# RWKV-7 layers of a vision model: a reordered front of each layer, key norms applied inside the transposed gram, and projections on all 128 rows

**Trace summary.** How to read it: one execution, slowest core, us unless ns; L and a number is a source line. 1 busy time by engine, 2 the same in 40 slices (tenths; PEclk the granted TensorE clock), 3 DMA queues, 4 the chain that set the end, 5 groups by cost and what they waited for, 6 DMA issues and landing times. The chain is left out here.

```text
span 438.8 us, 9057 instructions; the slowest of 8 cores (428.3 to 438.8 us)
## 1 busy us (share of the span) xinstructions
PE 406.1 (93%) x3630; PEld 290.7 (66%) x3630; DVE 202.5 (46%) x681; ACT 158.5 (36%) x442; POOL 67.0 (15%) x112
## 2 busy tenths in 40 slices
PE   6998898788979999999999999999999999999895
PEld 4676675575836676568566756685667766676695
DVE  2051131341025853676357634764375546854451
ACT  1445302235524522362217221722263124522660
POOL 0000005800030500050004100230014000500150
PEclk8799976969988999999999999999998999999999
DMA  7999492000013120404040404040313003000000
GB/s 204 324 339 315 125 316 96 0 1 1 0 19 151 29 110 1 168 1 140 0 169 0 140 0 168 2 139 2 126 43 137 2 21 148 2 2 1 0 1 14
DMA packets 5769, 37.98 MB, mean 87 GB/s; under 512 B 736, under 2 KB 1376, under 8 KB 3680
## 3 DMA queue, kind: packets, MB, share of 16 engines
q1 hardware_dynamic: 5728, 37.40, 25.3%
HBM read 37.27 MB, written 0.13 MB: 85 GB/s over the span
## 5 line engine op out<-in xcount | busy, mean ns | idle before, releaser
L91 PE MATMUL psum<-zeros 128*128 128x512 bf16 (+1 forms) x448 | 123.9, 401 | 2.6 <-POOL zeros L219 1.3
L91 PEld LDWEIGHTS psum<-zeros 128*128 128x128 bf16 x448 | 41.7, 102 | 43.2 <-issue 10.2
L1077 POOL TENSOR_TENSOR ar<-r,shrink 128x128 f32<-128x128 f32 x12 | 6.4, 555 | 177.6 <-ACT shrink L1469 177.6
L1033 ACT ACTIVATE squared<-centred 128x130 f32<-128x130 f32 x24 | 6.1, 303 | 45.9 <-DVE centred L1018 45.9
L1286 PE MATMUL psum<-mix_hidden,late_weights 128*128 128x130 f32 x144 | 17.7, 279 | 0.0
L1501 ACT ACTIVATE mix_rectified<-psum 128x130 f32<-128x130 f32 x36 | 8.1, 277 | 25.1 <-PE psum L1281 25.1
L1286 PEld LDWEIGHTS psum<-mix_hidden,late_weights 128*128 128x128 f32 x144 | 16.5, 190 | 0.7
L1425 DVE TENSOR_TENSOR mix_hidden<-mix_rectified 128x130 f32<-128x130 f32 x36 | 9.0, 291 | 14.4 <-ACT mix_rectified L1501 14.4
L1277 PE MATMUL psum<-xx,late_weights 128*128 128x130 f32 x72 | 12.8, 301 | 2.9 <-DVE xx L1421 2.9
L1277 PEld LDWEIGHTS psum<-xx,late_weights 128*128 128x128 f32 x72 | 9.4, 189 | 7.3 <-DVE xx L1421 5.8
L148 ACT ACT_TABLE_LOAD x7 | 9.0, 1283 | 14.4 <-PEq L428 4.6
(11 more groups left out here) (417 smaller groups left out, 942.9 us busy)
## 6 DMA issues: line engine op xcount, KB each, us to landing
late_weights<-late_dram SPq DMA_DIRECT2D x6, 1797.0 KB, 7.6
early_weights<-early_dram SPq DMA_DIRECT2D x6, 1455.0 KB, 6.5
tok_weights_then_experts<-experts_dram SPq DMA_DIRECT2D x1, 5388.0 KB, 21.3
ffn_weights<-ffn_dram SPq DMA_DIRECT2D x1, 2757.0 KB, 31.5
tok_weights_then_experts<-tok_dram SPq DMA_DIRECT2D x1, 2304.0 KB, 19.9
tok_weights_then_experts<-tok_dram SPq DMA_DIRECT2D x1, 1536.0 KB, 11.1
relu_weights<-relu_dram SPq DMA_DIRECT2D x1, 1059.0 KB, 23.8
moe_weights<-moe_dram SPq DMA_DIRECT2D x1, 931.0 KB, 36.5
```

The costliest lines, as they stand in the source:

```text
L91: pe.matmul(psum[:, bank, 0:columns], zeros[:, 0:128], zeros[:, 0:columns], start=True, stop=True)
L1033: act.activation(sq[:, m], xc[:, m], ACT.Square).then_inc(sm[p + "_squared"], 1)
L1077: gps.tensor_tensor(ar[:, m, :, 1], by_image(r[:, m])[:, :, 1:T], by_image(shrink[:, m])[:, :, 1:T], ALU.mult).then_inc(sm["rk_factors"], 1)
```

**Old kernel.**

- time, median of 3 runs (lowest, highest): 440.09 us (437.83, 440.24)
- time of the profiled execution: 440.62 us
- its span on the slowest core (all cores): 438.8 us (428.3 to 438.8)
- mean granted TensorE clock of the cores: 0.953 (core 3, the slowest) to 0.988 (core 2)
- busy share PE / PEld / DVE / ACT / POOL: 93% / 66% / 46% / 36% / 15%
- of it, matmuls of zeros (L91): 448, 123.9 us
- late_weights, early_weights: 6 loads each of 1797.0 KB in 7.6 us and 1455.0 KB in 6.5 us

**Reference program.**

```python
def time_mix(x, v_first, p, is_first_layer):
    xx = token_shift(x) - x
    xr, xw, xk, xv, xa, xg = [x + xx * p[n] for n in ("x_r", "x_w", "x_k", "x_v", "x_a", "x_g")]
    r = xr @ p['W_r']
    w = -softplus(-(p['w0'] + tanh(xw @ p['w1']) @ p['w2'])) - 0.5
    k = xk @ p['W_k']
    v = xv @ p['W_v']
    ...
        v = v + (v_first - v) * sigmoid(p['v0'] + xv @ p['v1'] @ p['v2'])
    a = sigmoid(p['a0'] + xa @ p['a1'] @ p['a2'])
    g = sigmoid(xg @ p['g1']) @ p['g2']
    kk = (k * p['k_k']).reshape(B, T, H, N)
    kk = kk / maximum(norm(kk, axis=-1, keepdims=True), 1e-12)
    k = k * (1.0 + (a - 1.0) * p['k_a'])
    decay = exp(-exp(w))
    y = wkv7(r, decay, k, v, -kk, kk * a)      # the recurrence over the tokens
    y = group_norm_heads(y, p['ln_x_w'], p['ln_x_b'], H)
    y = y + sum(r * k * p['r_k'], -1, keepdims=True) * v
    return (y * g @ p['W_o'], v_first)

def encoder_forward(x, params):
    for i in range(L):
        att, v_first = time_mix(layer_norm(x, ln1_w, ln1_b), v_first, p, i == 0)
        x = x + att
        x = x + channel_mix(layer_norm(x, ln2_w, ln2_b), p)     # relu(k @ W_ck)^2 @ W_cv
```

**Modification.**

- Six mixed inputs of 2 x 130 columns become six of 130 columns for the first 128 features, and three in which the last 64 features of two inputs share the 128 rows. A VectorE operation less is needed for each of three pairs.
- w and a go first. `wa1` is one matrix product of three terms, k follows, then w2, a2, r, v1, g1, v, v2, and all of them use 128 rows. Weights are filled up with zeros where a row has no part in them. So are those of the mean and variance, of W_o and of W_ck.
- ScalarE's Ln and Exp of the key norms are gone. `kk` stays without its norm; its squares (on GpSimd) are summed with the tokens on the partitions, and the inverse of the sum, `rho`, is a factor for each token (a value for each partition) in the transposed gram `turned` and in `nv`. The untransposed near block is no longer taken from the gram but is a VectorE transpose of `turned`.
- The gain of k goes to GpSimd, one pair of `bk` from GpSimd to VectorE; the affine step of the decay is folded into the scan (four scans over 65 columns for two over 130); the affine step of g goes to ScalarE.
- Matmuls of zeros in the front of a layer after the projections: 2 in place of 12.
- The early weights grow by the filled-up matrices.

In the cut diff, lines that are taken out are mostly left out, since the kernel above has them.

```diff
--- before.py
+++ after.py
+            PAIRS = ("x_w x_a", "x_k x_r", "x_v x_g")
+            mixed = {n: sbuf(rwkv, "mixed_" + n, C) for n in MIXES}
+            mixed.update({n: sbuf(rwkv, "mixed_" + n.replace(" ", "_"), C) for n in PAIRS})
+            ORDER = ["x_w", "x_a", "x_w x_a", "x_k", "x_k x_r", "x_r", "x_v", "x_v x_g", "x_g"]
...
-                pe.matmul(bank_of(mean), avg1[0:64], x[0:64, 1], start=False, stop=True).then_inc(sm[p + "_mean"], 1)
+                pe.matmul(bank_of(mean), avg1[:, :], x[:, 1], start=False, stop=True).then_inc(sm[p + "_mean"], 1)
...
+                        gps.wait_ge(*at("kk_ready", 2))
+                        gps.tensor_tensor(sq[:, :], kk[:, :], kk[:, :], ALU.mult).then_inc(sm["k_squared"], 1)
+                        for m in range(2):
+                            gps.wait_ge(*at("a2_tanh", m + 1))
+                            gps.tensor_scalar(gain[:, m], tha[:, m], derived[:, 3, m:m + 1], derived[:, 4, m:m + 1], ALU.mult, ALU.add).then_inc(sm["gained"], 1)
+                        gps.wait_ge(*at("r_copied", 1))
                         gps.wait_ge(*at("decays", 2))
...
                         for m in range(2):
                             gps.tensor_tensor(ar[:, m, :, 1], by_image(r[:, m])[:, :, 1:T], by_image(shrink[:, m])[:, :, 1:T], ALU.mult).then_inc(sm["rk_factors"], 1)
...
...
+                        def projection(bank, w, name, pair):
                             for m in range(2):
...
+                                out = psum[:, bank, C * m:C * m + C]
+                                pe.matmul(out, w[:, 0, 128 * m:128 * m + 128], mixed[name][:, :], start=True, stop=False)
+                                last = pe.matmul(out, w[:, 1, 128 * m:128 * m + 128], mixed[pair][:, :], start=False, stop=True)
                             return last
+                        def widen(outs, w, src):
+                            return [pe.matmul(out, w[:, 128 * m:128 * m + 128], src[:, :], start=True, stop=True) for m, out in enumerate(outs)]
...
+                            return [pe.matmul(bank_of(O_BANKS[m]), wl("W_o")[:, 1, 128 * m:128 * m + 128], src[:, 1], start=False, stop=not first)
...
+                        for i, name in enumerate(ORDER[:3]):
+                            pe.wait_ge(*at("mixed", i + 1))
+                            last = pe.matmul(LOW_WA, we("wa1")[:, i], mixed[name][:, :], start=(i == 0), stop=(i == 2))
+                        last.then_inc(sm["wa1_made"], 1)
+                        pe.wait_ge(*at("mixed", 5))
+                        projection(K_BANK, we("W_k"), "x_k", "x_k x_r").then_inc(sm["k_made"], 1)
+                        pe.wait_ge(*at("w1_tanh", 1))
+                        pe.wait_ge(*at("a1_copied", 1))
+                        for last in widen([bank_of(n) for n in W2_BANKS], we("w2"), low_wa):
+                            last.then_inc(sm["w2_made"], 1)
+                        widen([both(A2_BANK)[:, m] for m in range(2)], we("a2"), low_wa)[1].then_inc(sm["a2_made"], 1)
                         pe.wait_ge(*at("mixed", 6))
...
+                        projection(R_BANK, we("W_r"), "x_r", "x_k x_r").then_inc(sm["r_made"], 1)
                         pe.wait_ge(*at("mixed", 8))
...
+                        pe.matmul(LOW_V, we("v1")[:, 0], mixed["x_v"][:, :], start=True, stop=False)
+                        pe.matmul(LOW_V, we("v1")[:, 1], mixed["x_v x_g"][:, :], start=False, stop=True).then_inc(sm["v1_made"], 1)
+                        pe.wait_ge(*at("mixed", 9))
+                        pe.matmul(LOW_G, we("g1")[:, 0], mixed["x_g"][:, :], start=True, stop=False)
+                        pe.matmul(LOW_G, we("g1")[:, 1], mixed["x_v x_g"][:, :], start=False, stop=True).then_inc(sm["g1_made"], 1)
+                        pe.wait_ge(*at("w2_tanh", 2))
+                        projection(V_BANK, we("W_v"), "x_v", "x_v x_g").then_inc(sm["v_made"], 1)
                         pe.wait_ge(*at("v1_copied", 1))
...
+                        widen([both(V2_BANK)[:, m] for m in range(2)], we("v2"), low_v)[1].then_inc(sm["v2_made"], 1)
+                        pe.wait_ge(*at("k_squared", 1))
+                        pe.wait_ge(*at("a2_tanh", 2))
+                        for j in range(NB):
+                            for m in range(2):
+                                last = pe.matmul(KK_SUMS[half(j)], sq[:, m, T * j + 1:T * j + T], const("head_of")[:, m], start=(m == 0), stop=(m == 1))
+                        last.then_inc(sm["kk_sums"], 1)
                         pe.wait_ge(*at("g1_ready", 1))
...
+                        widen([both(G2_BANK)[:, m] for m in range(2)], we("g2"), low_g)[1].then_inc(sm["g2_made"], 1)
+                        pe.wait_ge(*at("kf_ready", 1))
+                        keep_clock(pe, 1, 2)
+                        pe.wait_ge(*at("b_ready", 3))
+                        pe.wait_ge(*at("rk_factors", 2))
...
-                            square(pe, chain(n, 0, 1), lambda j: turned[half(j), n, 0], lambda j: gram[half(j), n, j, 0])
-                            square(pe, chain(n, 1, 1), lambda j: gram[half(j), n, j, 0], lambda j: turned[half(j), n, 0]).then_inc(sm["power2_made"], 1)
-                        pe.wait_ge(*at("a2_tanh", 2))
+                            square(pe, chain(n, 0, 1), lambda j: turned[half(j), n, 0], lambda j: near[half(j), n])
+                            square(pe, chain(n, 1, 1), lambda j: near[half(j), n], lambda j: turned[half(j), n, 0]).then_inc(sm["power2_made"], 1)
...
+                                pe.matmul(bank_of(HID[m]), wl("W_ck")[:, 1, 128 * m:128 * m + 128], xx[:, 1], start=False, stop=True
...
                         def mix(name):
...
+                            m = " " in name
+                            dve.wait_ge(*at("shifted", m + 1))
+                            coef = we("mix_half")[:, PAIRS.index(name):PAIRS.index(name) + 1] if m else ve(name)[:, 0:1]
+                            dve.scalar_tensor_tensor(by_image(mixed[name][:, :]), by_image(xx[:, m]), coef, tokens[:, m], ALU.mult, ALU.add).then_inc(sm["mixed"], 1)
+                        for name in ORDER[:6]:
                             mix(name)
...
                         dve.wait_ge(*at("wa1_made", 1))
...
+                        dve.tensor_copy(low_wa[64:128], LOW_WA[64:128]).then_inc(sm["a1_copied"], 1)
+                        for name in ORDER[6:]:
+                            mix(name)
                         for m in range(2):
                             dve.wait_ge(*at("w2_tanh", m + 1))
...
+                            for j in range(NB):
+                                part = by_image(thw[:, m])[:, j]
+                                dve.tensor_tensor_scan(by_image(logw[:, m])[:, j], part, const("ones"), 0.0, ALU.add, ALU.add).then_inc(sm["decay_summed"], 1)
+                        dve.wait_ge(*at("kk_ready", 2))
+                        dve.wait_ge(*at("a2_tanh", 2))
+                        dve.scalar_tensor_tensor(kb[:, :], tha[:, :], 1.0, kk[:, :], ALU.add, ALU.mult).then_inc(sm["kb_ready"], 1)
+                        dve.wait_ge(*at("v1_made", 1))
+                        dve.tensor_copy(low_v[:, :], LOW_V).then_inc(sm["v1_copied"], 1)
                         dve.wait_ge(*at("gained", 2))
...
+                        dve.tensor_tensor(kf[:, :], both(K_BANK), gain[:, :], ALU.mult).then_inc(sm["kf_ready"], 1)
                         dve.wait_ge(*at("decays", 1))
                         dve.wait_ge(*at("kb_ready", 1))
                         dve.tensor_tensor(bk[:, :, 0:4:3], by_images(kb)[:, :, :, 1:T], by_images(grow)[:, :, :, 1:T], ALU.mult).then_inc(sm["b_ready"], 1)
+                        dve.wait_ge(*at("kf_ready", 1))
+                        dve.tensor_tensor(bk[:, :, 1:3], by_images(kf)[:, :, :, 0:64], by_images(grow)[:, :, :, 0:64], ALU.mult).then_inc(sm["b_ready"], 1)
                         dve.wait_ge(*at("decays", 2))
                         dve.tensor_tensor(ar[:, :, :, 0], by_images(kk)[:, :, :, 1:T], by_images(shrink)[:, :, :, 0:64], ALU.mult).then_inc(sm["b_ready"], 1)
+                        dve.wait_ge(*at("kk_sums", 1))
+                        dve.tensor_scalar(rho[:, 0], KK_SUMS, 1e-24, None, ALU.max).then_inc(sm["kk_floor"], 1)
+                        dve.wait_ge(*at("kk_floor", 1))
+                        dve.reciprocal(rho[:, 1], rho[:, 0]).then_inc(sm["rho_ready"], 1)
...
+                            dve.wait_ge(*at("rho_ready", 1))
+                            dve.scalar_tensor_tensor(turned[:, h, 0:2], spread(psum[:, GRAM[h], 256:320], 1, 2), rho[:, 1, h:h + 1], const("near_far"),
+                                                     ALU.mult, ALU.mult).then_inc(sm["turned_ready"], 1)
+                            dve.wait_ge(*at("turned_ready", h + 1))
+                            dve.transpose(near[:, h], turned[:, h, 0]).then_inc(sm["near_copied"], 1)
...
                         act.preload_act_table_set("exp_and_others")
```

(120 more changed lines are left out.)

77 lines of the change are left out of this document (14 added, 63 removed).

**Estimate beforehand.** The prediction took each layer to be bound by its chain of dependent steps, not an engine. It summed 6 x (2.5 + 1.7) = 25 us off 440 and predicted 416 us, range 406 to 428.

**After the run.** The edit saved 6.8% of the run time.

| | before | after |
|---|---|---|
| time, median | 440.16 us | 412.33 us |
| ratio, 95% interval | | 0.9317 (0.9267 to 0.9368) |
| time of the profiled execution | 440.62 us | 410.47 us |
| span of the slowest core | 438.8 us | 408.7 us |
| matmuls of zeros, by their weight loads | 448 | 388 |

The ratio leaves out one disturbed run that the median of after contains; 0.9317 x 440.16 is 410 us. Of the matmuls of zeros 60 are gone, 10 in each layer; the trace after holds records of 360 matmuls only, so 28 of the 388 are missing from it.

What follows compares the result with a forecast made beforehand.

Steps and rivals of the forecast that it cites:

- The tanh of w1 about 4.5 us earlier, the gram about 4: Layer front: with w and a first and Ln and Exp gone, tanh about 4.5 us earlier, gram about 4 us.
- the masking loses 1.5 us, so 2.5 us a layer: Gram masking: the 2.0 us v chain, rho, and a transpose and wait per head lose some, leaving 2.5 us a layer.
- The load alone: Layer front: the 1.28 us table load ahead of the tanh of w1 would fall into the wait for the norm.
- The 128-row form saves 1.7 us a layer: Outside the front: 0.5 us in W_ck, 0.5 in W_o, 0.7 in four norm sums; switches cost about 0.2 each.
- The larger early weights cost nothing: Early weight loads: though larger, they have most of a layer to land and cost nothing.
- The other side, a lower clock for want of fillers, 457 us: Front: ten fillers fewer lower TensorE's clock, 7 us of products double against 4.2 saved, about 457 us; slower 0.04.

**Why the forecast of 416 us held, and where it was off.**

The main cause is shown: in the old front the key norms (squares, head sums, floor, Ln, Exp) and then a table load of 1.28 us stood on ScalarE ahead of the tanh of w1, which needs none of them, and the chain w, decay, `ar` and `bk`, gram hung on that tanh. The new front takes them away from there. The tanh comes 4.49 us earlier after the first mixed input (5.95 to 1.46 us), the first gram matmul 3.92 us earlier. With the norms put back on ScalarE ahead of the tanh, and nearly all else of the change kept, the first gram matmul was 4.10 us later and the kernel took 434.4 us, ratio 0.985 to the kernel before, against 0.932 for the full change. The 128-row form outside the front gave 0.976 alone, so beside it the order of w first, the shared mixed inputs and the work moved to GpSimd show no gain of their own as long as the norms stay ahead of w: their kernel is 0.9% slower than the one with the 128-row form alone, and the two intervals (0.979 to 0.991 and 0.971 to 0.981) overlap. (That kernel also had r and g1 ahead of w2, eight matmuls of zeros in the wait and a factor of 1 in the gram, so a small gain of theirs is not ruled out.) One thing stays open: no run kept the Ln and Exp of the norms and put them behind the tanh of w1, so it isn't shown how much of the gain is the order alone and how much the work that is gone.

Point by point:

- **The tanh of w1 about 4.5 us earlier, the gram about 4.** Right: 4.49 and 3.92 us. The count forward through the new order, with durations of the same operations from the old trace, came out within 0.1 us in these two sums. Single terms did not: GpSimd's squares and gain were counted as two operations of 0.69 us and are three, of 0.62, 0.61 and 0.61, and `ar` took 0.95 us for 0.67. So it is partly luck that the sums came out this close.
- **Of this, the masking loses 1.5 us, so 2.5 us a layer.** This is the term that was mis-sized. The masking starts 3.93 us earlier, as much as the gram, and the head sums of rk, behind the masking and the first squarings, 3.42 us. (With the new front alone and the 64-row halves kept, the kernel took 419.4 us, ratio 0.950, which is 3.6 us a layer.) The forecast took the chain of v, which stands ahead of the masking, at 2.0 us as the old trace shows it. It measured 1.45 us, since those 2.0 us held waits for GpSimd: v_difference took 0.68 us and ended 0.29 us after GpSimd's products for `bk` (192.80), which the change moves to VectorE, and the next step took 0.85 us and ended 0.29 us after GpSimd's product rk (193.68). In the new kernel they take 0.41 and 0.48 us without either. With rk moved back beside that chain in the new kernel, the chain took 1.92 us, yet the masking started no later (9.40 us after the first mixed input for 9.46), since `ar` was then shorter by 0.54 us. So the shorter chain makes up for the later start that `rho` and the wait of `ar` give it, and it explains, by this count, about 0.5 of the 0.9 us between 2.5 and 3.4. The rest is that the factor, the transposes and their waits cost less than was set aside for them, 0.5 us: of the 3.93 us at the start of the masking 0.5 are gone by the head sums of rk.
- **The load alone.** The forecast named the load first, but the load is the smaller part. Held back until its input was ready, so that the tanh came 1.27 us later, it made the first gram matmul 0.71 us later, the head sums of rk 0.37 us later, and a whole layer 0.35 to 0.37 us longer where the granted clock stayed at 1.00. The kernel took 414.9 us (ratio 0.940 against 0.932, with intervals that overlap). TensorE was at work on k in that time, and w2 could not have started before 0.6 us after the tanh's end.
- **The 128-row form saves 1.7 us a layer.** Right as a sum. Alone, in the kernel before, it gave 430.6 us, ratio 0.976, or 1.75 us a layer; its second layer was 1.55 us shorter, at a granted clock of 1.00 in both. The traces of before and after give, in the second layer, 0.27 us from y to the new x around W_o, 0.89 us from there to the x at the end of the layer (n2 and the channel mix), and 0.44 us from that x to the first mixed input (n1): 1.60 us. The forecast's terms of 0.5 us for W_o and 0.5 for W_ck were too high, since they measure 0.27 and 0.41 (W_ck from its first product to the first of W_cv, 3.20 before and 2.79 after). Its 0.7 for the four norm sums was too low, with about 0.9 left for them. The switch is what costs: two 128-row products take 0.65 us ahead of 64-row ones and 0.45 us in a uniform stretch. In W_ck the two 64-row halves use different rows and go side by side: the two took 0.42 us up to the next product (216.16 to 216.58), and a single one in n1 as much (176.64 to 177.06). That overlap does not pay for the two switches. The Trainium skill (TensorEngine Tiling (Array Packing), Key Properties) states that changing the tiling mode drains TensorE; the 0.2 us lost at each switch agree with it.
- **The larger early weights cost nothing.** They landed in 7.8 us for 6.5, with the request at 186.42 and the next layer's first sum at 211.56, 25 us later.
- **The other side, a lower clock for want of fillers, 457 us.** It did not happen. From the first mixed input to the gram TensorE was busy 7.74 of 7.98 us, and the granted clock was 1.00, the 2.4 GHz level, in this stretch of all six layers, as in the kernel before. The waits that the fillers had covered are gone with the norms.

The sum for the second layer is 3.42 us for the front and 1.60 for the rows, with 0.15 us lost between the head sums of rk and y: 4.87 us. The mean of the layers is 5.0 us, 30 us in all; forecast were 4.2 us a layer and 25. (440 less 25 is 415; the forecast says 416.) The forecast held because its largest step, the gram 4 us earlier, was right and its allowance for the masking was too careful by 0.9 us, which the range took in.

**What to carry to other kernels.**

Where one engine serves two chains in program order, look at what stands ahead of the chain that ends last: a reduction that enters only as a factor can be applied later, where it is a value for each partition and an existing operation takes it along. Count the new order forward with the old trace's durations, but take an operation's duration from a row where the neighbour engine was quiet, or add the wait where the new order puts the two side by side. Halves of a product on fewer rows are not cheaper in time than full ones with zeros; each change of form between them cost 0.2 us here, also where two halves on different rows ran side by side.

**What the runs showed of the hardware that was not expected.**

In these traces VectorE's operations on two SBUF tensors stand still while a product of two tensors that GpSimd had begun before them runs, and end 0.28 to 0.29 us after it. `ar` took 0.95 us where rk ran from 181.69 to 182.61: it ended at 182.89, 0.28 us after rk; with rk held back until `ar` was written, `ar` took 0.41 us, and v_difference, started at 184.20 beside rk, ended at 185.09, 0.29 us after rk's end at 184.80. The wait moved, and the time of the kernel hardly did (409.5 us, a single run, for 410). The Trainium skill (SBUF — State Buffer, SBUF: two separate sides) states that a VectorE instruction with two SBUF inputs and a GpSimd instruction that reads SBUF share a port pair, which the first to start holds for its whole instruction while the other blocks; these rows agree. Beside GpSimd's TENSOR_SCALAR the wait was hardly there: in the changed kernel gain_gate ran on GpSimd from 183.30 to 184.59 (two instructions), and the step of v that started at 183.54 took 0.48 us. Started 0.23 us ahead of gain_gate, in the kernel with the table load late, it took 0.43. For that pair the measurement decides: no block of the length of an instruction.
